# Scores in four row blocks per head group, and the scaling and splitting of w1 moved between engines

**Profile.** How to read it: one execution, slowest core, us unless ns; L and a number is a source line. 1 busy time by engine, 2 the same in 40 slices (tenths; PEclk the granted TensorE clock), 3 DMA queues, 4 the chain that set the end, 5 groups by cost and what they waited for, 6 DMA issues and landing times.

```text
span 80.7 us, 1491 instructions; the slowest of 8 cores (77.8 to 80.7 us)
## 1 busy us (share of the span) xinstructions
PE 72.5 (90%) x514; PEld 63.5 (79%) x514; DVE 52.1 (65%) x129; ACT 44.2 (55%) x101; POOL 34.5 (43%) x59
## 2 busy tenths in 40 slices
PE   5799998999999399999999999999999999999500
PEld 2178786956797287969999999999999999999400
DVE  0002968989999999969567544229776586064860
ACT  6102252729495494377679688882584299472000
POOL 6600003425994999999984330000770041000230
PEclk9999999999999999999999999999999999999985
DMA  0879899999300000000000000000000003000012
GB/s 3 245 158 273 297 290 347 222 172 381 133 8 4 0 0 0 0 0 8 4 0 0 0 4 0 8 0 0 0 0 0 0 8 106 24 0 0 0 38 92
DMA packets 2743, 5.70 MB, mean 71 GB/s; under 512 B 688, under 2 KB 1328, under 8 KB 2480
## 3 DMA queue, kind: packets, MB, share of 16 engines
q1 hardware_dynamic: 2736, 5.61, 24.0%
HBM read 5.08 MB, written 0.52 MB: 70 GB/s over the span
## 4 chain that ended last, share of the span: by engine, by line
PE 70%; DVE 17%; DMA 4%; issue 3%; POOL 1%; POOLq 1%
PE psum L967 16%; PE psum L976 14%; PE psum L930 11%; PE psum L837 8%; DVE w_l L672 8%; PE psum L919 5%; PE psum L947 5%; DMA xT<-x_t 4%; PE psum L847 3%; PE psum L908 3%; PE psum L898 3%; DVE probs L638 2%; DVE stats L579 2%; POOL rstd L281 1%; DVE x L597 1%
## 5 line engine op out<-in xcount | busy, mean ns | idle before, releaser
L281 POOL TENSOR_TENSOR rstd<-var_in,neg_half 128x1 f32<-128x1 f32 (+1 forms) x12 | 7.5, 626 | 39.0 <-DVE var_in L592 28.4
L684 DVE TENSOR_TENSOR hid_l<-hid_f,hid_h 128x256 fp32r<-128x256 f32 x18 | 7.9, 451 | 7.1 <-ACT hid_h L450 7.1
L437 ACT ACTIVATE hid_f<-psum,small_c 128x256 f32<-128x256 f32 x18 | 8.3, 468 | 5.3 <-PE psum L967 5.2
L293 POOL TENSOR_TENSOR probs<-probs,row_max 128x616 f32<-128x616 f32 x8 | 10.0, 1268 | 1.2 <-DVE row_max L646 1.2
L967 PE MATMUL psum<-xn_h,w_h 128*128 128x256 f32 x36 | 10.4, 288 | 0.0
L930 PEld LDWEIGHTS psum<-vbd,pT 128*128 128x128 f32 x80 | 9.5, 192 | 0.9 <-issue 0.8
L976 PE MATMUL psum<-w_h,hid_h 128*128 128x256 f32 x36 | 10.1, 281 | 0.0
L976 PE MATMUL psum<-w_l,hid_h 128*128 128x256 f32 x36 | 10.0, 279 | 0.0
L976 PE MATMUL psum<-w_h,hid_l 128*128 128x256 f32 x36 | 10.0, 279 | 0.0
L967 PE MATMUL psum<-xn_l,w_h 128*128 128x256 f32 x36 | 10.0, 278 | 0.0
L967 PE MATMUL psum<-xn_h,w_l 128*128 128x256 f32 x36 | 10.0, 278 | 0.0
(11 more groups left out here) (87 smaller groups left out, 154.7 us busy)
## 6 DMA issues: line engine op xcount, KB each, us to landing
w_f<-w SPq DMA_DIRECT2D x2, 1152.0 KB, 11.6
wT<-w_att SPq DMA_DIRECT2D x4, 256.0 KB, 6.6
xT<-x_t SPq DMA_DIRECT2D x2, 256.0 KB, 4.3
xs<-x_tok SPq DMA_DIRECT2D x2, 256.0 KB, 5.0
out<-resid SPq DMA_DIRECT2D x4, 128.0 KB, 1.8
rows_b<-rows SPq DMA_DIRECT2D x1, 384.0 KB, 11.7
ctxT<-ctx_t SPq DMA_DIRECT2D x1, 154.0 KB, 5.1
mask_sb<-mask SPq DMA_DIRECT2D x1, 38.5 KB, 6.6
```

Of the source, the lines that this page charges most:

```text
L281: g.tensor_tensor(rstd[:, stage, t, 0:n], var_in[:, stage, t, 0:n], neg_half[:, 0:n], ALU.pow).then_inc(rstd_ready[stage], 1)
L293: g.tensor_tensor(part, part, row_max[:, t, gr * GH:(gr + 1) * GH].unsqueeze(2).to_broadcast([P, GH, KEYS]), ALU.subtract).then_inc(shifte ...
L437: s_.activation(hid_f[:, n % RING], psum[:, UP_BANKS[n], 0:SEQ], ACT.Gelu, bias=small_c[:, f:f + 1]).then_inc(gelu_done, 1)
L684: v.tensor_tensor(hid_l[:, s], hid_f[:, s], hid_h[:, s].bitcast(F32), ALU.subtract).then_inc(hid_low, 1)
```

**Old kernel.**

- measured time, median (2 runs, 81.92 to 82.07): 81.99 us
- time of the profiled execution: 82.39 us
- its span, slowest core (all cores 77.8 to 80.7): 80.7 us
- TensorE matmuls busy: 72.5 us (90%)
- TensorE weight loads busy (overlap the matmuls): 63.5 us (79%)
- VectorE busy: 52.1 us (65%)
- ScalarE busy: 44.2 us (55%)
- GpSimd busy: 34.5 us (43%)
- mean granted TensorE clock of the slowest core: 0.984

**Reference program.**

```
x = layernorm(x + softmax(x x^T, over the queries) x)                      # stage A, 16 x 256 x 256
Q, K, V = x Wq^T, ctx Wk^T, ctx Wv^T ; 16 heads of 16, 77 context keys
s = where(mask, -1e9, Q K^T / 4)
x = layernorm(x + softmax(s) V Wo^T + b_o)                                 # stage B
n = x / |x| * sqrt(256)
light = gelu((n * g_l) W1_l + b1_l) W2_l + b2_l                            # 256 -> 128 -> 256
heavy = gelu((n * g_h) W1_h + b1_h) W2_h + b2_h                            # 256 -> 1024 -> 256
x = layernorm(x + light + heavy)                                           # stage C
```

**Modification.**

- Scores: the contraction of a head group is cut into four blocks of 32 rows with two heads each (154 columns) in place of two blocks of 64 rows with four heads (308 columns). Both groups of a tile go into the same four banks, in one `score(t)`, so there are two sets of four banks for the four tiles. The block-diagonal K has half the columns and is written by two ScalarE operations instead of four.
- w1: VectorE multiplies w1 by the gain in place (new `scale_w1`), ScalarE copies the product to the high part, and GpSimd subtracts for the low part (new `low_w1` there); VectorE's `low_w1` is gone. Five of its six pieces stand ahead of `shift` of tile 0 in GpSimd's order, the sixth behind the last `low_w2`.
- The orders of all engines and the tables of banks are changed. The masking operations stay on VectorE.

```diff
-ROWS = 64
+ROWS = 32
 BLOCKS = P // ROWS
 BH = ROWS // DK
...
-SCORE_BANKS = (6, 6, 4, 0, 4, 0, 4, 0)
+SCORE_BANKS = (0, 0, 4, 4)
...
         def scores_of(t, gr):
-            first = SCORE_BANKS[GROUPS * t + gr]
-            return psum[:, first:first + BLOCKS, 0:BH * KEYS]
+            first = SCORE_BANKS[t]
+            return psum[:, first:first + BLOCKS, gr * BH * KEYS:(gr + 1) * BH * KEYS]
...
# GpSimd
+            def low_w1(i):
+                d, cols, _ = W1_PARTS[i]
+                pool.wait_ge(w1_high, i + 1)
+                g.tensor_tensor(w1_l[:, d, cols], w1_f[:, d, cols], w1_h[:, d, cols].bitcast(F32), ALU.subtract
+                                ).then_inc(w1_low, 1)
...
+            set_ones()
             power(A, 0)
             power(A, 1)
-            set_ones()
             power(A, 2)
+            low_w1(0)
             power(A, 3)
-            shift(0, 0)
             add_bo(0)
             add_bo(1)
             add_bo(2)
+            low_w1(1)
+            low_w1(2)
+            low_w1(3)
+            low_w1(4)
+            shift(0, 0)
+            shift(0, 1)
             add_bo(3)
-            shift(0, 1)
-            join_b2()
+            shift(1, 0)
+            shift(1, 1)
+            shift(2, 0)
+            shift(2, 1)
             low_w2(0)
             low_w2(1)
             low_w2(2)
+            shift(3, 0)
             low_w2(3)
+            shift(3, 1)
+            power(B, 0)
             low_w2(4)
-            shift(1, 0)
             low_w2(5)
-            shift(1, 1)
-            shift(2, 0)
             low_w2(6)
+            power(B, 1)
             low_w2(7)
             low_w2(8)
-            shift(2, 1)
-            shift(3, 0)
-            shift(3, 1)
-            power(B, 0)
+            low_w1(5)
+            join_b2()
...
# ScalarE
             def high_w1(i):
-                d, cols, gamma = W1_PARTS[i]
-                if i == 0:
-                    act.wait_ge(w1_loaded, 16)
-                    act.wait_ge(small_loaded, 16)
-                s_.activation(w1_h[:, d, cols], w1_f[:, d, cols], ACT.Copy, scale=small_c[:, gamma:gamma + 1]
-                              ).then_inc(w1_high, 1)
+                d, cols, _ = W1_PARTS[i]
+                act.wait_ge(w1_scaled, i + 1)
+                s_.activation(w1_h[:, d, cols], w1_f[:, d, cols], ACT.Copy).then_inc(w1_high, 1)
...
# VectorE
-            def low_w1(i):
+            def scale_w1(i):
                 d, cols, gamma = W1_PARTS[i]
-                dve.wait_ge(w1_high, i + 1)
-                v.scalar_tensor_tensor(w1_l[:, d, cols], w1_f[:, d, cols], small_c[:, gamma:gamma + 1],
-                                       w1_h[:, d, cols].bitcast(F32), ALU.mult, ALU.subtract).then_inc(w1_low, 1)
+                if i == 0:
+                    dve.wait_ge(w1_loaded, 16)
+                    dve.wait_ge(small_loaded, 16)
+                v.tensor_scalar(w1_f[:, d, cols], w1_f[:, d, cols], small_c[:, gamma:gamma + 1], None, ALU.mult
+                                ).then_inc(w1_scaled, 1)
...
+            scale_w1(0)
             args(A, 2)
-            a_norm(1)
-            statistics(A, 3)
+            args(A, 3)
+            scale_w1(1)
+            scale_w1(2)
+            scale_w1(3)
+            scale_w1(4)
+            scale_w1(5)
             a_norm(2)
-            moments(A, 3)
-            mask_scores(0, 0)
-            args(A, 3)
-            row_maxima(0, 0)
             a_norm(3)
-            low_w1(0)
-            low_w1(1)
-            low_w1(2)
-            low_w1(3)
-            mask_scores(0, 1)
-            row_maxima(0, 1)
-            low_w1(4)
-            low_w1(5)
             mask_v(0)
             mask_v(1)
+            mask_scores(0, 0)
+            mask_scores(0, 1)
+            row_maxima(0, 0)
+            row_maxima(0, 1)
             mask_scores(1, 0)
             mask_scores(1, 1)
+            mask_scores(2, 0)
+            mask_scores(2, 1)
             row_maxima(1, 0)
-            mask_scores(2, 0)
             row_maxima(1, 1)
...
# TensorE
-            def score(t, gr):
+            def score(t):
                 pe.wait_ge(q_high, t + 1)
...
-                for a in range(BLOCKS):
-                    rows = slice(a * ROWS, (a + 1) * ROWS)
-                    e = t_.matmul(scores_of(t, gr)[:, a], qT[rows, t % 2, gr],
-                                  kbd[rows, gr, t // TOK].rearrange("p h k -> p (h k)"),
-                                  start=True, stop=True, tile_position=(a * ROWS, 0))
+                for gr in range(GROUPS):
+                    for a in range(BLOCKS):
+                        rows = slice(a * ROWS, (a + 1) * ROWS)
+                        e = t_.matmul(scores_of(t, gr)[:, a], qT[rows, t % 2, gr],
+                                      kbd[rows, gr, t // TOK].rearrange("p h k -> p (h k)"),
+                                      start=True, stop=True, tile_position=(a * ROWS, 0))
                 e.then_inc(scored, 1)
...
             query(1)
...
             spread_v(1)
...
+            score(0)
...
             turn_x1(2)
...
             turn_x1(3)
...
+            query(2)
+            pe.wait_ge(masked, 2)
+            score(1)
...
+            score(2)
+            pe.wait_ge(masked, 4)
+            query(3)
             turn_probs(0, 0)
+            pe.wait_ge(masked, 6)
+            score(3)
             turn_probs(0, 1)
             turn_probs(0, 2)
...
+            project_out(2)
...
             up(0)
```

More of the change, by code:

```diff
@@ L66 @@
 A_SCORE_BANKS = (0, 1, 2, 3)
[L67 to L70, removed]
-SCORE_BANKS = (6, 6, 4, 0, 4, 0, 4, 0)
[L72 to L80, removed]
+K_BANKS = (4,)
+A_CTX_BANKS = (5, 6, 0, 1)
+V_BANKS = (7,)
+X1T_BANKS = (2, 3, 5, 6)
+SPREAD_BANKS = (4, 7)
+Q_BANKS = (5, 6, 4, 0)
+SCORE_BANKS = (0, 0, 4, 4)
+TURN_BANKS = (1, 2, 3, 1, 2, 3, 4, 6, 7, 4, 7, 0)
+PV_BANKS = (0, 1, 3, 1)
+ATT_BANKS = (5, 2, 6, 2)
+PROJECT_BANKS = (0, 5, 4, 0)
+XN_BANKS = (2, 5, 6, 7)
+UP_BANKS = (3, 6, 7, 4, 5, 1, 3, 4, 0, 5, 1, 3, 6, 7, 4, 0, 5, 1)
+DOWN_BANKS = (2, 6)
 GAMMA_AT = FC
@@ L204, in decoder_layer @@
             sem(n) for n in ("x1_turned", "x1t_copied", "q_ready", "q_high"))
-        scored, masked, maxed, shifted, exped = (sem(n) for n in ("scored", "masked", "maxed", "shifted", "exped"))
+        scored, maxed, shifted, exped = (sem(n) for n in ("scored", "maxed", "shifted", "exped"))
+        masked = sem("masked")
         p_turned, pt_copied, pv_done, inv_ready, att_ready = (
@@ L383, in high_q @@
                 if t >= 2:
-                    act.wait_ge(scored, GROUPS * (t - 1))
+                    act.wait_ge(scored, t - 1)
                 s_.activation(qT[:, t % 2], bank(Q_BANKS[t], GROUPS, P), ACT.Copy).then_inc(q_high, 1)
@@ L467, in _ @@
             high_w1(3)
-            copy_v()
+            high_w1(4)
+            high_q(0)
             high_q(1)
+            high_w1(5)
+            high_w2(0)
             copy_x1t(2)
             copy_x1t(3)
[L472 to L476, removed]
             high_w2(1)
@@ L479, in _ @@
             high_w2(2)
+            exponentials(0, 0)
             high_q(3)
+            exponentials(0, 1)
             copy_pt(0, 0)
             copy_pt(0, 1)
+            exponentials(1, 0)
             copy_pt(0, 2)
-            exponentials(1, 0)
+            exponentials(1, 1)
             copy_pt(1, 0)
-            exponentials(1, 1)
             exponentials(2, 0)
             copy_pt(1, 1)
+            exponentials(2, 1)
             copy_pt(1, 2)
+            copy_pt(2, 0)
             high_att(0)
-            copy_pt(2, 0)
-            exponentials(2, 1)
+            copy_pt(2, 1)
+            copy_pt(2, 2)
             exponentials(3, 0)
             high_att(1)
+            copy_pt(3, 0)
+            b_norm(0)
             exponentials(3, 1)
[L496 to L501, removed]
+            high_att(2)
             b_norm(1)
             high_xn(0, 0)
+            copy_pt(3, 1)
             high_xn(0, 1)
-            high_att(2)
+            copy_pt(3, 2)
+            b_norm(2)
             gelu(0)
             high_hidden(0)
+            high_att(3)
             gelu(1)
@@ L510, in _ @@
             gelu(2)
-            high_att(3)
             gelu(3)
+            high_hidden(2)
+            high_hidden(3)
             gelu(4)
-            high_hidden(2)
             gelu(5)
             gelu(6)
-            high_hidden(3)
+            b_norm(3)
+            high_hidden(4)
+            high_hidden(5)
+            high_hidden(6)
+            high_xn(1, 0)
+            high_xn(1, 1)
             gelu(7)
-            high_hidden(4)
-            b_norm(2)
-            high_hidden(5)
+            high_hidden(7)
             gelu(8)
[L523 to L526, removed]
+            gelu(9)
             high_hidden(8)
-            high_xn(1, 1)
-            gelu(9)
             high_hidden(9)
@@ L633, in mask_scores @@
             def mask_scores(t, gr):
```

(220 more changed lines are left out.)

41 lines of the change are left out of this document (14 added, 27 removed).

**After the run.**

| | before | after |
|---|---|---|
| time of the profiled execution, us | 82.39 | 84.45 |
| its span, slowest core (all cores) | 80.7 (77.8 to 80.7) | 82.7 (79.1 to 82.7) |
| TensorE matmuls, share of the span | 90% | 86% |
| GpSimd busy, us | 34.5 | 38.7 |
| mean granted TensorE clock, lowest core | 0.983 | 0.969 |

The account below looks back on a forecast made before the run. TensorE was taken to set the time from 28.4 us on, VectorE before. VectorE's and the scores' savings are mostly lost waiting for GpSimd; one output projection moved ahead, 1.0 us, stays: 82.0 less 1.1 gives 80.9 us, between 79.3 and 82.4.

Parts of the forecast that it names:

- the rest is TensorE's unchanged work: From the first up on: apart from one output projection moved ahead, TensorE's work stays as it was.
- TensorE's other matmuls: Feed-forward matmuls behind the scores: part of TensorE's unchanged work, with no change of time given.
- The scaling: VectorE multiplying w1 by the gain: about 2.9 us in place of 6.4 us for w1's low part.
- The masks: VectorE's masks start near 24 us, with both halves of V spread and three tiles scored early.
- The estimate of 6.3 us more: w1's low part on GpSimd: 2304 columns at 0.727 us for 256, no idle time there between 28.4 and 40 us.
- The first subtraction of the row maxima: GpSimd's first shift, behind five pieces of w1: starts near 28 us.
- the last piece of w1: GpSimd's last low part of w1: ready near 48 us, when up began before.
- the score saving is mostly lost in waiting for GpSimd: Up to the first up: of 2.4 us saved on scores, most goes in waits for GpSimd's w1 pieces and shifts.
- The estimate of 0.65 us a tile: TensorE's scores: four narrower blocks together take about 0.65 us, so 0.6 us less a tile, 2.4 us in all.
- The rival by which they would cost 1.9 us a tile: Scores: blocks don't overlap, 16 records at 0.117 us, GpSimd's shifts later; 83.8 us. Slower by over 2%: 0.08.
- The 1.1 us of the forecast: Whole kernel: net gain taken off 82.0 us to give 80.9 us.
- one more output projection: TensorE ahead of the first up: one output projection moved there, 1.0 us, the gain that stays.

**Why the prediction was wrong.**

The forecast was 80.9 us, 1.1 us faster, from 79.3 to 82.4; the changed kernel was slower by a ratio of 1.0464 (1.039 to 1.0537), with executions of 84.45 and 85.24 us.

**The main cause** is ScalarE's new order, which waits for data that nothing needs yet while TensorE needs ScalarE. The first copy of w2 was put ahead of the copies of x1's transposes of tiles 2 and 3. On the slowest core ScalarE stood 2.29 us until w2 landed, TensorE was idle for 2.53 us behind it, and then ran 4 us at a mean granted clock of 0.57, so that eight records of a query took 2.05 us and not 1.16. Later `b_norm(2)`, the normalisation of tile 2 for the residual, ahead of the first gelu made ScalarE wait 1.3 to 1.5 us for that tile's statistics, and TensorE 0.7 to 0.8 us, on every core. With the copies of w2 moved back behind tile 2's queries the ratio was 1.0266 (1.0082 to 1.045); with the first gelu also ahead of that normalisation it was 1.0104 (0.9912 to 1.0295). These two orders hold 3.6 of the 4.6 per cent, by the middles of intervals that are up to 4 points wide; the second order alone gave no ratio.

**The step that failed first** was a term missing from the sum. The forecast said that behind the changes on VectorE, GpSimd and in the scores "the rest is TensorE's unchanged work". It took ScalarE's order as no constraint, though the diff shows the copy of w2 moved ahead of two copies that feed TensorE, and w2 is the last of the loads. In its place the runs showed up to 2.5 us of idle TensorE and slow matmuls behind it. The wait hits cores unevenly: between none and 2.3 us on ScalarE in one execution. A kernel on 8 cores is timed by its slowest core, so a late w2 on one core is enough; the earliest core, 79.1 us, was within the range of the kernel before (77.8 to 80.7). The same early copy put into the kernel before cost nothing (ratio 1.003, 0.9987 to 1.0072), though it blocked ScalarE for up to 1.6 us, since TensorE had 2.4 us of spreading V to do meanwhile. The loss needs both: the blocked ScalarE and a TensorE with nothing placed between.

**The clock** was not in the forecast. The granted clock fell behind TensorE's long wait at 24.8 us on the slowest core, and near 43 us, behind a new wait of 0.57 us for VectorE's normalised attention, on three others: 0.50 for about 3 us on each. With useless matmuls in three of TensorE's waits a mean clock below 0.98 became rare (5 of 32 core spans against 10 of 16, and against 12 of 24 with only the copies of w2 moved), so the falls come with the idle stretches and not with the amount of work. An idle stretch then costs its length and the slower work behind it, here 0.9 us for one query alone. That agrees with the Trainium skill, TensorE: Matmul & The Clock Gate, Part 1, by which the gate goes by how busy the array has been lately. The filled kernel was still slow (ratio 1.0493, 1.0355 to 1.0631), because a fill does nothing for the core that waits for w2: that one took 84.0 us and the others 79.6 to 80.9.

**That TensorE's other matmuls would take what they took before** failed too. The smaller block-diagonal K moved all tensors behind it in SBUF by 2464 bytes, and 54 `up` matmuls took 6.34 us instead of 6.12 at the same clock. Moving the same tensors in the kernel before by 96 bytes, and nothing else, gave 6.34 us on all cores, some 0.7 us over all 216 matmuls of the feed-forward stage (an estimate from 0.31 us for 99 of them), and a ratio of 1.0102 (1.0002 to 1.0201). In three kernels with the tensors at the old address 6.12 us came back on 5, 6 and 8 of the eight cores, and the others took 6.36. By these numbers the placement is about a fifth of the loss and not its main cause: the changed kernel with only its tensors moved back had a ratio of 1.0545 (1.0447 to 1.0642), though its earliest core came about 1 us earlier.

**VectorE.** The scaling was put at 2.9 us and took 2.4. The masks were forecast near 24 us and came at 21.8 on the slowest core.

**GpSimd.** The estimate of 6.3 us more was good (5.9). The first subtraction of the row maxima was forecast near 28 us and came at 26.0; the last piece of w1 was forecast near 48 us and ended at 48.6. But the first `up`, at 49.6 us on the slowest core, did not wait for it, and neither did tile 2's normalisation: behind that piece and the sum of the biases GpSimd stood idle for 0.6 to 2.2 us on every core. That the score saving is mostly lost in waiting for GpSimd was right in kind and too large in size. The pieces of w1 ahead of the first subtraction made the first exponentials wait 2.4 us on core 6, and TensorE 0.7 us behind them; on four of the eight cores it waited there for 0.4 to 0.7 us, on the others not at all. The losses above are larger and come from ScalarE's order.

**The scores.** The estimate of 0.65 us a tile in place of 1.24 was a little low; it took 0.81 us, or 1.44 for two tiles in a row. The four blocks do overlap (16 records in 0.81 us), as the Trainium skill, TensorEngine Tiling (Array Packing), Key Properties, says of tiles that load and multiply in parallel. The rival by which they would cost 1.9 us a tile did not come about; its direction was right by another way, which is luck. Nor does its 83.8 us follow from its terms: 1.9 us in place of 1.24, four times, is 2.5 us more than before, 84.5 us. The 1.1 us of the forecast is not added up from its terms either.

**Where the saving went** shows on a core that got w2 early and kept a clock of 1.00 (core 6, 79.1 us after, 79.3 before). From 16 to 50 us its score records took 3.1 us instead of 5.5, and TensorE stood idle for 3.6 of the 34 us and not 1.5. The first `up` still began at 46.1 us and not 46.7, with one more output projection, 1.0 us, ahead of it: up to there the forecast was about right on this core. Behind it the wait of 0.8 us for the attention copy and the slower feed-forward matmuls took the gain back.

**What stays open.** With both orders mended and the tensors moved back, a single execution took 81.02 us; the same with blocks of 64 rows had a ratio of 0.9906 (0.986 to 0.9953). Both lie near the 80.9 us of the forecast, but whether the blocks of 32 rows are worth anything by themselves these runs do not tell. What sets the matmul's pace is not shown either: with the activations at a remainder of 32 bytes of 128 both 113 and 118 ns occurred, at a remainder of 0 only 117 to 120 ns, and no others were tried. No run took apart the waits for masks and first exponentials (0.4 to 1.1 us); near them the clock still fell on two or three cores with ScalarE's order mended.

**What to carry to other kernels.**

When a diff reorders an engine's list, read for each moved entry what it waits for, and whether anything behind it in that list feeds the engine that sets the time; a wait for the last load belongs behind everything that does not need that load. Price an idle stretch of TensorE with the clock behind it, and look at the slowest core, since a wait for a load differs from core to core. When an engine stands ahead of a late result, look first at what that engine itself waited for. When a tensor changes its size, compare the time of one unchanged instruction before and after, on all cores: a new address can cost about a per cent with no wait anywhere in the profile.

**What the runs showed of the hardware.**

- The pace of fp32r matmuls (128x256, all operands in SBUF at multiples of 32 bytes) depended on where the activations lay, and not on that alone. At the old placement (the kernel before and four kernels of the experiments) 54 `up` in a row took 113.3 ns each on 34 of 40 cores and 117.8 ns on the other 6, and 45 `down` in a row took, in the kernel before, 118.2 ns on seven cores and 114.0 ns on the one whose `up` were the slower ones. At the new one (the changed kernel and five others) the `up` took 117.4 or 118.7 ns on all 48 cores, and the 45 `down`, in the kernel before moved by 96 bytes, 120.2 ns. The granted clock was 1.00 at either pace. By the Trainium skill, SBUF — State Buffer, Operand start alignment, a 4-byte operand may start at any multiple of 4 bytes; all addresses here are legal by that, and the runs show the difference in speed.
- The granted clock fell behind waits as short as 0.57 us on some cores and not on others with the same wait: near 43 us on three of the eight cores, which all waited 0.6 us there; and behind the wait of 0.7 to 0.8 us for the attention copy, near 50 to 54 us, it fell on none. Whether a core falls cannot be told from the length of the wait alone.
- The arrival of the last load differed by some 3 us between cores of one execution: the first copy of w2 could start without a wait at 20.1 us on core 3 and had to wait until 23.5 us on core 2.
